# Order of loads and size of the last node blocks in a two-layer graph network

**Profile.** The page is one execution under the profiler, slowest core; times in us unless marked ns, Lnnn a source line. Parts: engine busy times, 40 slices in busy tenths (PEclk is TensorE's granted clock), DMA queues, the critical chain, the costliest instruction groups (busy, mean ns, idle before and its releaser), DMA issues. The chain is left out here.

```text
span 2855.7 us, 24132 instructions
## 1 busy us (share of the span) xinstructions
PE 1834.3 (64%) x6020; PEld 1033.8 (36%) x6020; DVE 1783.8 (62%) x2581; ACT 994.3 (35%) x2075; POOL 2162.5 (76%) x2166
## 2 busy tenths in 40 slices
PE   4999999999999999981222222366666534334444
PEld 1554544544544545541111111233333322222222
DVE  6999999999999999984555544322222222222222
ACT  3666666666666666650000000000000001111111
POOL 6788888888888888756777777677777777777772
PEclk9999999999999999999999999856565655555555
DMA  5321111111111111101111121110111012232221
GB/s 182 99 78 43 31 31 31 31 28 26 31 31 31 31 23 30 30 11 17 21 21 20 20 21 20 30 14 14 13 14 13 13 36 76 69 87 72 75 74 47
DMA packets 194027, 113.26 MB, mean 40 GB/s; under 512 B 137893, under 2 KB 171562, under 8 KB 192866
## 3 DMA queue, kind: packets, MB, share of 16 engines
q1 hardware_dynamic: 130078, 91.68, 12.0%
q0 software_dynamic: 62720, 19.79, 6.2%
q10 hardware_dynamic: 1092, 0.24, 0.0%
HBM read 72.02 MB, written 39.52 MB: 39 GB/s over the span
## 5 line engine op out<-in xcount | busy, mean ns | idle before, releaser
L1032 POOL DMA_INDIRECT ag_tab<-ag_all,row_t x392 | 388.5, 991 | 119.5 <-issue 118.9
L1019 POOL DMA_INDIRECT stage_all<-a_tab,g_all x392 | 369.9, 944 | 133.7 <-issue 133.7
L756 POOL DMA_INDIRECT g_all<-f_tab,src_t x392 | 380.0, 969 | 119.8 <-issue 119.8
L395 POOL DMA_INDIRECT f_tab<-f_all,row_t x392 | 391.4, 998 | 93.1 <-issue 71.1
L380 POOL DMA_INDIRECT x_all<-in_x,src_t x384 | 370.6, 965 | 120.0 <-issue 114.5
L526 PE MATMUL p_e<-rows,wts 17*128 17x512 f32 x392 | 403.0, 1129 | 66.8 <-ACT al L456 66.8
L521 PE MATMUL p_hb<-rows,wts 16*128 16x512 f32 x392 | 404.5, 1133 | 1.4 <-ACT rows L440 0.8
L530 PE MATMUL p_wm<-rows,wts 17*128 17x512 f32 x392 | 401.4, 1125 | 2.4 <-DVE e L587 2.4
L540 PEld LDWEIGHTS p_f<-out_sum,ratio 128*128 128x128 f32 x1568 | 341.8, 331 | 153.3 <-issue 153.3
L540 PE MATMUL p_f<-out_sum,ratio 128*128 128x16 f32 x1568 | 352.3, 376 | 8.8 <-ACT f_all L474 7.0
L1169 DVE TENSOR_TENSOR_SCAN h_acc<-h_keep,h_acc,h_two 16x1024 f32<-16x1024 f32 x49 | 114.4, 2334 | 319.6 <-PE h_two L1102 319.6
(11 more groups left out here) (128 smaller groups left out, 3189.6 us busy)
## 6 DMA issues: line engine op xcount, KB each, us to landing
mask_b<-mask_d SPq DMA_DIRECT2D x49, 512.0 KB, 4.1
ag_tab<-zeros SPq DMA_DIRECT2D x8, 1568.0 KB
x_all<-ag_tab SPq DMA_DIRECT2D x23, 512.0 KB, 4.2
f_tab<-none_rows SPq DMA_DIRECT2D x8, 833.0 KB, 8.7
x_all<-in_x,src_t POOLq DMA_INDIRECT x392, 2.4
f_tab<-f_all,row_t POOLq DMA_INDIRECT x392, 2.2
g_all<-f_tab,src_t POOLq DMA_INDIRECT x392, 2.5
stage_all<-a_tab,g_all POOLq DMA_INDIRECT x392, 2.3
```

The costliest lines, as they stand in the source:

```text
L395: pool.indirect_dma_start(f_tab, bass.IndirectOffsetOnAxis(ap=row_t[:, k:k + 1], axis=0), f_all[:, k, :], None) \
L756: pool.indirect_dma_start(g_all[:, k, :], None, f_tab[0:N, :], bass.IndirectOffsetOnAxis(ap=src_t[:, k:k + 1], axis=0)) \
L1019: pool.indirect_dma_start(stage_all[:, k, F:LK], None, a_tab, bass.IndirectOffsetOnAxis(ap=g_all[:, k, F:XW].bitcast(i32), axis=0)) \
L1032: pool.indirect_dma_start(ag_tab, bass.IndirectOffsetOnAxis(ap=row_t[:, k:k + 1], axis=0), ag_all[:, k, :], None) \
```

**Timings so far.**

- Time, median of 3 runs: 2861.75 us (2860.95 to 2863.45)
- The profiled execution's own time: 2857.45 us
- Its span: 2855.7 us
- GpSimd busy (all of the program): 2162.5 us, 76%
- TensorE busy, 2336 to 2810 us: 201.66 of 474 us, granted clock 0.55
- GpSimd busy, 2336 to 2810 us: 362.44 of 474 us
- GpSimd busy, 2810 to 2856 us: 2.00 of 46 us

**Computes.**

```python
h = jnp.maximum(_layernorm(x, axis=-1), 0.0)
x = x + _L0_gnn_ref(h, edge_attr_16, W_msg, b_msg, W_attn, b_attn, src, dst)
h = jnp.maximum(_layernorm(x, axis=-1), 0.0)

def _sage_conv(x, edge_index, W_l, b, W_r, num_nodes):
    src, dst = (edge_index[0], edge_index[1])
    msg_sum = jax.ops.segment_sum(x[src], dst, num_segments=num_nodes)
    deg = jax.ops.segment_sum(jnp.ones((edge_index.shape[1],), x.dtype), dst, num_segments=num_nodes)
    agg = msg_sum / jnp.maximum(deg, 1.0)[:, None]
    return agg @ W_l + b + x @ W_r

h1 = jax.nn.relu(_sage_conv(h, edge_index, W1_l, b1, W1_r, n))
out = x + _sage_conv(h1, edge_index, W2_l, b2, W2_r, n)
```

**Change tried.** Three small blocks take the place of five, each of 16 rows on 128, 122 and 112 partitions. The indirect DMAs of the tile of padding are left out in both hops, with the semaphore counts to match and that tile's buffers set to zero. On SyncE, load_edges(m) stands ahead of load_nodes(m + 2), and a block's store follows one step after it, not two. On ScalarE the rstd of block m + 1 stands ahead of the staging and the row copy of block m.

```diff
-for parts, k in ((P, NK // 2), (P, NK // 4), (P, NK // 4), (106, NK // 4), (106, NK // 4)):
+for parts, k in ((P, NK // 2), (122, NK // 2), (112, NK // 2)):
     BLOCKS.append((BLOCKS[-1][0] + BLOCKS[-1][1] * BLOCKS[-1][2], parts, k))
...
+def real_tiles(i):
+
+    return range(T - 1 if i == NI - 1 else T)
+
+
+def landed(i):
+
+    return 16 * sum(len(real_tiles(k)) for k in range(i % RING, i + 1, RING))
...
-                    for t in range(T):
+                    for t in real_tiles(i):
                         k = i * T + t
                         pool.indirect_dma_start(g_all[:, k, :], None, f_tab[0:N, :], bass.IndirectOffsetOnAxis(ap=src_t[:, k:k + 1], axis=0)) \
                             .then_inc(g_full[i % RING], 16)
...
+                nc.vector.memset(g_all[:, NTL - 1, :], 0.0)
+                nc.vector.memset(stage_all[:, NTL - 1, EK:LK], 0.0)
...
                 for m in range(NT):
+                    load_edges(m)
+                    if m >= 1:
+                        store(m - 1)
                     if m + S - 1 < NT:
                         load_nodes(m + S - 1)
-                    load_edges(m)
-                    if m >= 2:
-                        store(m - 2)
-                store(NT - 2)
                 store(NT - 1)
...
                 def scatter(i):
                     pool.wait_ge(mean_done, i + 1)
                     pool.sem_inc(pool_gate, 1)
-                    for t in range(T):
+                    for t in real_tiles(i):
...
                 for m in range(NT):
+                    if m + 1 < NT:
+                        layernorm_rstd(nc, act, ls, m + 2, epsc, vs[:, 0:wide(m + 1)], lnv[:, 0:wide(m + 1)], rs[:, 0:wide(m + 1)])
                     mean_in(m)
                     rows_out(m)
-                    if m + 1 < NT:
-                        layernorm_rstd(nc, act, ls, m + 2, epsc, vs[:, 0:wide(m + 1)], lnv[:, 0:wide(m + 1)], rs[:, 0:wide(m + 1)])
                     relu(m)
```

More of the change, by code:

```diff
@@ L25 @@
 NC = EP // CHUNK
+assert EP - E >= P
 NTL = EP // P
@@ L751, in _ @@
                     if i >= RING:
-                        pool.wait_ge(g_full[i % RING], 16 * T * (i // RING))
+                        pool.wait_ge(g_full[i % RING], landed(i - RING))
                     pool.sem_inc(pool_gate, 1)
-                    for t in range(T):
+                    for t in real_tiles(i):
                         k = i * T + t
@@ L836, in norm @@
                 def norm(i):
-                    dve.wait_ge(g_full[i % RING], 16 * T * (i // RING + 1))
+                    dve.wait_ge(g_full[i % RING], landed(i))
                     if i > 0:
@@ L1023, in in_place @@
                 def in_place(i):
-                    pool.wait_ge(sent[i % RING], 16 * T * (i // RING + 1))
+                    pool.wait_ge(sent[i % RING], landed(i))
                     pool.sem_inc(placed, 1)
@@ L1084, in forth @@
                 def forth(i):
-                    pe.wait_ge(g_full[i % RING], 16 * T * (i // RING + 1))
+                    pe.wait_ge(g_full[i % RING], landed(i))
                     if i > 0:
```

**Effect.** Run time went down by 0.54%.

| | before | after |
|---|---|---|
| Time, median of 5 runs | 2862.13 us (2860.95 to 2863.93) | 2846.07 us (2846.03 to 2848.15) |
| The profiled execution's own time | 2857.45 us | 2846.07 us |
| Its span | 2855.7 us | 2843.0 us |
| First scatter starts | 2304.69 us | 2307.10 us |
| Last scatter ends | 2812.36 us | 2813.71 us |

The ratio after to before is 0.9946, 95% interval 0.9931 to 0.9960: 15.5 us faster, between 11 and 20 (the medians differ by 16.1 us). The two traces agree as follows. The tail is 14.0 us shorter. From the start of the first hop's last gather to the end of the last scatter it was 1012.5 us (1799.88 to 2812.36), and is 1010.45 us (1803.26 to 2813.71); with the one gather fewer ahead of it (1.25 us) that is 3.3 us. Together 17.3 us.

What follows compares the result with a forecast made beforehand. The prediction took GpSimd's stream of indirect DMAs and, behind it, a serial tail as the bound. The last add moves from 2852.9 to 2838 us, 15 us less with 3.8 us of DMAs included: 2846.5 us, range 2840 to 2853.5.

Steps and rivals of the forecast that it cites:

- Full blocks are paced by GpSimd, so edge loads issued ahead gain nothing there: Full blocks: most wait for GpSimd's 16 scatters, 20.2 us, so loading edges ahead of the previous block's add gains nothing.
- Three indirect DMAs fewer on the path, 3.8 us: GpSimd's serial streams: one DMA fewer in each (gather, gather, scatter), about 1.27 us each, moves block 22's edge load earlier.
- The tail in steps: After the last scatter: adds of blocks 22 to 25 last until about 2807.7, 2819, 2831 and 2838 us, against 2852.9 before.
- The rstd ahead of the staging costs some 3.4 us for each of blocks 23 and 24: Tail, ScalarE: add, statistics, rstd and staging then stand in series, some 3.4 us more for blocks 23 and 24.
- The loads of the small blocks are hidden: Tail: the loads of the three 16-row blocks that follow block 22 should be hidden; no size given.
- The slower outcome I had named: Full blocks: staging's wait for the next block's statistics adds 1 us to each of 23, giving 2870 us; slower, chance 0.04.

**Why the prediction was right.**

I forecast 2846.5 us, 15 us less than before, and measured were 2846.07 us and, by the ratio, 15.5 us less. The main cause is the tail, the work after the last scatter: it fell from 43.3 to 29.3 us, 14.0 of some 17 us, and with the five small blocks put back alone it grew to 38.6 us again (time ratio to before 0.9975 against 0.9946). Block 22 below is the last full block, 23 to 25 are the three small ones. Two blocks fewer pay 9.3 us, since small blocks follow each other in series and one of 8 rows still takes 7.4 us where one of 16 takes 11.1.

- **Full blocks are paced by GpSimd, so edge loads issued ahead gain nothing there.** Right. Edge loads of full blocks stayed 20.5 us apart (20.2 before), and SyncE's wait only moved, from 384.3 us for VectorE's add to 398.4 us for GpSimd's count.
- **Three indirect DMAs fewer on the path, 3.8 us.** Right for the two gathers, wrong for the scatter. Block 22's edge rows were forecast 3.8 us earlier; counted from the first hop's last gather, with the gather fewer ahead of it, they went out 2.3 us earlier (two gathers are 2.5 us). The padding's scatter was the very last one, behind the count that block 22 waits for. With the padding put back alone, the kernel needed 47.7 us from block 22's edge load to the end, against 47.3 us. From that load on it was 62.4 us before, so 15.1 us of the gain lie there and 2.3 us ahead of it. That the time itself rose by 4.6 us by ratio with the padding back proves nothing, as the interval is some 6 us each way.
- **The tail in steps: block 22 adds, then 23, 24 and 25, some 11.5, 11.5 and 7 us apart.** Right: second adds end at 2811.61, 2822.75, 2833.87 and 2840.70 us, 11.1, 11.1 and 6.8 apart. The tail was 2.7 us shorter than the 32 us that my steps add up to; 1.2 of that is block 22, which was ready 2.1 us before the last scatter's end and not 0.8. This part is luck: its sixteen last products took 2.0 us here, at a granted clock of 1.00, and 3.7 us in the execution before that I had read, at 0.50. With the products ahead of them that is 2.2 us of the 14.0, and no run ties it to the change: 13 of the 23 full blocks had the short time before, and 14 after.
- **The rstd ahead of the staging costs some 3.4 us for each of blocks 23 and 24.** The mechanism was right, its price here was not. In the changed kernel TensorE stands idle for 4.61 and 4.08 us ahead of these two turns. But with ScalarE's order put back alone the tail fell by only 1.5 us, not 6.5, as the second gap held another wait underneath: block 24's edge rows, on 122 partitions, took 7.6 us from issue to staging. (Some 0.9 us of the shortfall is again the clock of block 22's products, 0.50 in that execution.) With 117 partitions as well they took 2.5 us, and the tail fell to 23.0 us, 6.3 us below the changed kernel's; the whole kernel was then at 0.9906 of before.
- **The loads of the small blocks are hidden.** True in the changed kernel, but thanks to SyncE's new order, which I gave no share. With its old order put back alone the tail grew by 5.7 us. Some 4 us of them are again the 122 partitions: the nodes of block 24 were in flight on two DMA engines just when the scatters that block 22 waits for were to land, and block 22's edge rows went out 4.1 us later. At 117 partitions they went out on time, and 3.3 us were left, half of them the slower products of that execution (granted clock 0.50).

So the sum came out right with three steps off. The scatter of the padding was counted as 1.3 us and gave none; that the traces still show no less than forecast is luck, the 2.2 us of clock. The rstd was priced at 6.8 us for the two blocks, where undoing it alone gained 1.5, and SyncE's order had no price, where undoing it cost 5.7. These two leave the sum as it is, since in the changed kernel the rstd is the wait that shows and the loads are hidden; what they get wrong is what each edit is worth. Their common ground is that I had taken all loads of a size for equally fast, and never asked by how many DMA engines a block of 122 partitions is carried. The changed kernel's order hides that load twice, once behind the rstd and once by issuing the nodes after the count is in. Added up, the tail's 14.0 us are 9.3 for the blocks and 5.7 for SyncE's order, less 1.5 for ScalarE's: 13.5, each by one run with one part undone. What the new blocks alone would do under both old orders was not run, and how the changed kernel does with both its orders and 117 partitions was not run either.

The slower outcome I had named, 1 us more for each full block by the new wait for the next block's statistics, did not come: the turn had that much room within GpSimd's 20 us.

**What to carry to other kernels.**

When a stage is paced by one engine's stream, ask what follows the stream's last item, and count the steps in series there rather than the work: two small blocks fewer were worth more than all else. Before a load's or an activation's place in the program is given a price, find the wait underneath it; it shows once the one on top is gone. Cut a remainder by what its loads cost, not so that the numbers come out even: 117 partitions were usable in 2.5 us where 122 took 7.6 us. And when two traces differ by a few microseconds, look at the granted clock of the products on the path first; here it was 2.2 us of 14.0.

**What the runs showed of the hardware.**

A load issued from SyncE's queue on 122 partitions ran at 40 to 51 GB/s with a DMA share of 0.12 to 0.13, two engines of 16, and took 7.6 us until it could be used; the same rows on 117 partitions had 168 GB/s and 2.5 us. The Trainium skill, page "DMA: Bandwidth & Descriptors", section "Why a DMA increments its semaphore by 16 and not by 1", states the rule: such a DMA is spread over the largest number of engines up to 16 that divides the slowest dimension of both sides. That gives 2 for 122 and 13 for 117. The traces agree with the 2; for 117 the share of 0.46 is mixed with another transfer, so the 13 is not shown.

Such a slow load also held up others. With it in flight, GpSimd's count of landed scatters reached SyncE 4.1 us later (13.95 instead of 18.03 us before the last scatter's end), and 18.07 us before it at 117 partitions. It is argued, not shown, that this is because a scatter is complete only when its part on those two busy engines is.

The same sixteen products of a full block took 2.0 us at a granted clock of 1.00 and 3.7 us at 0.50 (2.4 and 1.2 GHz), and both occur within each of the traces. No run here shows what decides between them.
